# Earlier weight loads, scales behind the mixed rows, and retention's gates and transposes among its scores, in a token-mixer, retention and mixture-of-experts kernel

**Trace summary.** One profiled execution on the slowest core, in us unless ns is written; L12 is line 12 of the kernel. 1 busy time (PEld: TensorE's weight loads), 2 busy tenths in 40 slices (PEclk: granted clock), 3 DMA queues, 4 the chain that ended last, 5 costly groups with the idle time before them and its releaser, 6 DMA issues.

```text
span 844.1 us, 11018 instructions
## 1 busy us (share of the span) xinstructions
PE 656.8 (78%) x3188; PEld 417.5 (49%) x3188; DVE 477.8 (57%) x1467; ACT 280.3 (33%) x577; POOL 245.7 (29%) x190
## 2 busy tenths in 40 slices
PE   3699899899997868495598988989986858889600
PEld 1346657457486433142256666676665844344300
DVE  5444888897578333134555548867836883234306
ACT  1445263462417422131043252442442444223200
POOL 0102002031011657386122301301201116577720
PEclk9979999999899977678699999979977989567955
DMA  9990100101034899744790004100103428994469
GB/s 301 382 288 0 51 25 7 50 32 50 32 127 158 240 263 243 249 59 57 228 296 0 26 26 130 51 0 31 51 1 106 155 68 236 259 242 75 60 162 363
DMA packets 67932, 109.34 MB, mean 130 GB/s; under 512 B 7320, under 2 KB 46727, under 8 KB 67504
## 3 DMA queue, kind: packets, MB, share of 16 engines
q1 hardware_dynamic: 55184, 92.31, 34.0%
q0 software_dynamic: 11264, 12.31, 9.2%
q10 hardware_dynamic: 1440, 4.19, 1.3%
HBM read 77.35 MB, written 35.65 MB: 134 GB/s over the span
## 4 chain that ended last, share of the span: by engine, by line
PE 41%; DMA 17%; DVE 17%; issue 10%; DVEq 6%; POOL 4%; ACT 3%; POOLq 1%; ACTq 0%; SPq 0%
PE bank L778 12%; DMA acc<-arena,dst_ring 11%; PE bank L786 10%; PE bank L967 7%; DMA arena<-zrows,src_ring 4%; PE bank L1079 3%; DMA arena<-acc 2%; DVE firsts L1249 2%; POOL arena L458 2%; DVEq L1253 2%; POOL acc L464 2%; PE bank L1053 2%; PE bank L1046 1%; PE bank L1075 1%; PE bank L941 1%
## 5 line engine op out<-in xcount | busy, mean ns | idle before, releaser
L778 PE MATMUL bank<-arena,wregion 128*128 128x512 f32 x224 | 109.0, 646 | 14.4 <-DVE arena L1363 10.0
L786 PE MATMUL bank<-wregion,arena 128*128 128x256 f32 x512 | 114.2, 382 | 2.2 <-DVE arena L1336 2.2
L1431 DVE SCALAR_TENSOR_TENSOR arena<-arena,bank 64x96 f32<-64x96 f32 x128 | 40.1, 313 | 132.7 <-ACT arena L662 131.8
L464 POOL DMA_INDIRECT acc<-arena,dst_ring x64 | 94.9, 1482 | 55.6 <-DMA acc<-arena,dst_ring 32.1
L786 PEld LDWEIGHTS bank<-wregion,arena 128*128 128x128 f32 x512 | 97.4, 192 | 18.8 <-issue 3.3
L967 PE MATMUL bank<-wregion,arena 128*128 128x512 f32 x192 | 90.2, 621 | 6.0 <-ACT arena L676 6.0
L778 PEld LDWEIGHTS bank<-arena,wregion 128*128 128x128 f32 x224 | 45.7, 208 | 70.5 <-issue 53.3
L458 POOL DMA_INDIRECT arena<-zrows,src_ring x64 | 64.4, 1007 | 35.9 <-issue 24.2
L930 PE MATMUL bank<-ident_s,arena 128*128 128x128 f32 x128 | 33.2, 350 | 44.1 <-DMA arena<-zrows,src_ring 41.7
L967 PEld LDWEIGHTS bank<-wregion,arena 128*128 128x128 f32 x192 | 36.9, 198 | 49.6 <-issue 44.8
L523 POOL TENSOR_TENSOR arena<-arena 128x512 f32<-128x512 f32 x16 | 20.8, 1301 | 132.6 <-ACT arena L735 132.6
(11 more groups left out here) (186 smaller groups left out, 1096.4 us busy)
## 6 DMA issues: line engine op xcount, KB each, us to landing
wgu_ring<-w_gu SPq DMA_DIRECT2D x38, 384.0 KB, 5.9
arena<-w_gu SPq DMA_DIRECT2D x26, 384.0 KB, 6.7
acc<-zero SPq DMA_DIRECT2D x4, 2304.0 KB, 16.9
arena<-acc SPq DMA_DIRECT2D x18, 512.0 KB, 6.7
wdn_ring<-w_down SPq DMA_DIRECT2D x38, 192.0 KB, 6.4
zrows<-zW SPq DMA_DIRECT2D x8, 640.0 KB, 3.2
arena<-w_down SPq DMA_DIRECT2D x26, 192.0 KB, 7.2
acc<-ybuf SPq DMA_DIRECT2D x8, 512.0 KB, 3.0
```

Of the source, the lines that this page charges most:

```text
L464: pool.indirect_dma_start(a[:, :], bass.IndirectOffsetOnAxis(ap=dst_ring[0:USED, k:k + 1], axis=0), slot_out[0:USED, k, :], None, bounds_c ...
L778: last = pe.matmul(bank[:, dst + m, :], w[:, kb, at + m * P:at + (m + 1) * P], src[:, kb, :], start=(kb == 0), stop=(kb == KB - 1))
L786: last = pe.matmul(bank[:, dst + s // 2, (s % 2) * D:(s % 2 + 1) * D], lhs(s, kb), w[:, kb, :], start=(kb == 0), stop=(kb == blocks_in - 1))
L1431: last = dve.scalar_tensor_tensor(out=h2[rows, j % 2, :], in0=sg2[rows, j % 2, :], scalar=w, in1=bank[rows, 2 + j % 2, F:2 * F], op0=ALU.m ...
```

**Timings so far.**

| What | Before |
|---|---|
| median of 3 runs | 843.64 us |
| profiled execution, its span | 845.9 us, 844.1 us |
| TensorE matmuls / VectorE / ScalarE / GpSimd busy | 656.8 / 477.8 / 280.3 / 245.7 us |
| granted TensorE clock, mean | 0.862 |
| `L778` (products by feature): idle before, of it for VectorE's mixed rows of `L1363` | 14.4 us, 10.0 us |
| `w3` load (`L382`): issued at, issue to landing | 334.8 us, 16.7 us |
| chain of waits, scatters of layer 0: first begins, last ends | 290.03 us, 401.56 us |
| chain of waits, scatters of layer 1: first begins, last ends | 711.53 us, 814.26 us |
| the same, gathers issued at | 363.32, 366.43, 369.53, 372.63 us |

**Reference program.**

```python
# mixer, for each sequence (h: layer norm of x, hh: h shifted by one row)
x = x + sigmoid(r) * wkv(k, v) @ Wo.T
h = layer_norm(x); hh = time_shift(h)
x = x + sigmoid((h*cm_mr + hh*(1-cm_mr)) @ Wcr.T) * (silu((h*cm_mk + hh*(1-cm_mk)) @ Wkey.T) @ Wval.T)
# experts, used twice: 6 of 64 experts a token, an expert takes its first 48 tokens
scores = sigmoid(x @ gate_w); ids = grouped_topk(scores + bias)
y = segment_sum(down(silu(gate(rows)) * up(rows)) * w) + silu(x @ ws_gate) * (x @ ws_up) @ ws_down
# retention: q, k rotated; D: decay and causal mask
o = ((q * scale) @ k.T * D) @ v
out = (rms_norm(o) * silu(g)) @ Wo
```

**Modification.**

- Scales (mixer): `prep_scale` of the sequence before moves behind the first mixed rows (`cmix[:, 0]`).
- Loads: the last turn's expert weights get places that nothing else uses, and no longer wait for the shared expert's rows to be stored; those rows use two buffers (which are also the slots' outputs) and are stored from ScalarE's queue. `w3` is loaded in two parts, the larger one as soon as the mixer's last product is done, ahead of the first experts' weights, the rest when the shared expert's gate products of three sequences are done.
- Retention: for the steps with a sequence before, the gates of tiles 2 and 3 go behind the turning of q and k and behind the first scores; the next sequence's rows are turned ahead of the last tile's products, and ScalarE copies them there; the second mask comes before the next scales.
- Some semaphores are merged, and gates and products of the shared expert get a tile of their own.

```diff
+TURNED = (SEQS - 1) * KB * T
...
+        pair_temps = take(2 * KB * P + 4 * F + 2 * P)
+        slot_out = take(RING, D)
+
+        wgu_first = take(FIRST, 2 * KB * 2 * F)
+        wgu_last = take(RING, 2 * KB * 2 * F)
+        wdn_first = take(FIRST, 2 * D)
+        wdn_last = take(RING, 2 * D)
+        take = carve(pair_temps)
         xgT = take(2, KB, P)
         sg2 = take(2, F)
         h2 = take(2, F)
         h2T = take(2, P)
-        slot_out = take(RING, D)
-
-        wgu_first = take(FIRST, 2 * KB * 2 * F)
-        wdn_first = take(FIRST, 2 * D)
-        lasts = take(RING * (2 * KB * 2 * F + 2 * D))
-        take = carve(lasts)
-        wgu_last = take(RING, 2 * KB * 2 * F)
-        wdn_last = take(RING, 2 * D)
-        take = carve(lasts)
-        sh_gate = take(SEQS, SUB, F)
-        sh_prod = take(SEQS, SUB, F)
-        sh_out = take(SEQS, SUB, D)
-        sh_hT = take(2, T)
+        sh_hT = carve(pair_temps)(2, T)
+        sh_out = slot_out.rearrange("p (b s) d -> p b s d", s=SUB)
...
-        GATES, FIRST_GATES = ((0, 6), (1, 7), (2, 2), (3, 3)), ((2, 0), (3, 1), (0, 6), (1, 7))
+        GATES, FIRST_GATES = ((0, 6), (1, 7), (2, 7), (3, 5)), ((2, 0), (3, 1), (0, 6), (1, 7))
...
                 load_first(layer)
                 store_rows(SEQS - 1, SEQS * (layer + 1) - 1)
-                for b in range(SEQS):
-                    sp.wait_ge(S["sh_out_ready"], SEQS * layer + b + 1)
-                    sp.dma_start(seq_rows(acc[layer][1], b), sh_out[:, b]).then_inc(S["sh_stored"], 16)
-                sp.wait_ge(S["sh_stored"], 16 * SEQS * (layer + 1))
-                load_last(layer, range(RING))
+                load_last(layer, range(LAST_EARLY))
+                if layer == 0:
+                    sp.wait_ge(S["sh_gu_done"], SEQS - 1)
+                    sp.dma_start(wregion[:, 0:TURNED], w3[:, 0:TURNED]).then_inc(S["w3_loaded"], 16)
+                load_last(layer, range(LAST_EARLY, RING))
...
             sp.wait_ge(S["cr_done"], SEQS)
             load_turned(0)
+            sp.wait_ge(S["kv_done"], 2 * SEQS)
+            sp.dma_start(wregion[:, TURNED:], w3[:, TURNED:]).then_inc(S["w3_loaded"], 16)
             store_last(0)
             stream_pairs(0)
-            sp.dma_start(wregion[:], w3).then_inc(S["w3_loaded"], 16)
             scatters_over(0)
...
             def shared_rows(layer, b):
                 act.wait_ge(S["sh_down_done"], SEQS * layer + b + 1)
-                act.activation(sh_out[:, b], bank[:, SH_DOWN[b]:SH_DOWN[b] + 2, :].rearrange("p c (s d) -> p (c s) d", d=D),
+                if b >= 2:
+                    act.wait_ge(sh_stored[b % 2], 32 * layer + 16)
+                act.activation(sh_out[:, b % 2], bank[:, SH_DOWN[b]:SH_DOWN[b] + 2, :].rearrange("p c (s d) -> p (c s) d", d=D),
                                ACT.Copy).then_inc(S["sh_out_ready"], 1)
+                act.wait_ge(S["sh_out_ready"], SEQS * layer + b + 1)
+                act.dma_start(seq_rows(acc[layer][1], b), sh_out[:, b % 2]).then_inc(sh_stored[b % 2], 16)
...
+            def rows_turned(b):
+                for half in range(2):
+                    act.wait_ge(S["tw_done"], b * 2 + (half + 1))
+                    two = slice(half * T // 2, (half + 1) * T // 2)
+                    act.activation(wT[:, :, two], bank[:, half, :].rearrange("p (m t) -> p m t", m=KB), ACT.Copy)\
+                       .then_inc(S["wT_ready"], 1)
+
             def retention(b, now=True, prev=True, nxt=True):
-                if now:
-                    for half in range(2):
-                        act.wait_ge(S["tw_done"], b * 2 + (half + 1))
-                        two = slice(half * T // 2, (half + 1) * T // 2)
-                        act.activation(wT[:, :, two], bank[:, half, :].rearrange("p (m t) -> p m t", m=KB), ACT.Copy)\
-                           .then_inc(S["wT_ready"], 1)
+                if now and not prev:
+                    rows_turned(b)
...
-                    gates((2, 3))
                 elif prev:
                     fetch_sigmoid()
                     turned_in(b + SEQS, 1)
...
                 if now:
                     qk_in(range(SUB))
                 if prev and now:
+                    gates((2, 3))
                     act.wait_ge(S["sc_raw"], b)
                     act.wait_ge(S["scale_z_ready"], b + SEQS)
                     act.sem_inc(S["gated"], 1)
                     for s in range(SUB):
                         last = act.activation(sc[:, s], sc[:, s], ACT.Sigmoid, scale=scale_z[:, s:s + 1])
                     last.then_inc(S["sc_ready"], 1)
-                    rows_in(b + SEQS)
                 if now:
                     if not prev:
                         gates((2, 3))
                     for s in range(SUB):
+                        if s == 2 and prev:
+                            rows_in(b + SEQS)
+                        if s == SUB - 1 and nxt:
+                            rows_turned(b + 1)
                         act.wait_ge(S["ret_done"], b * SUB + (s + 1))
...
                     for halves in (range(2),) if prev else (range(0, 1), range(1, 2)):
-                        turn_halves(y2_next, 0, "y2n_ready", "tw_done", b * 2, halves)
+                        if not prev:
+                            turn_halves(y2_next, 0, "y2n_ready", "tw_done", b * 2, halves)
...
                         prep_router(b + SEQS, 1)
-                        for s, at in GATES[2:]:
-                            pe.wait_ge(S["v3_ready"], b * SUB + (s - 1))
-                            project(b, s, at, wg_s, "g_done")
...
                     turn_qk(range(SUB))
+                    if prev:
+                        project(b, *GATES[2], wg_s, "g_done")
...
                     pe.wait_ge(S["qkT_ready"], b * SUB + SUB)
-                    if prev:
-                        pe.wait_ge(S["gs_ready"], b * SUB + SUB)
                     scores(0)
-                    if not prev:
-                        for s, at in FIRST_GATES[2:]:
-                            project(b, s, at, wg_s, "g_done")
+                    for s, at in GATES[3:] if prev else FIRST_GATES[2:]:
+                        project(b, s, at, wg_s, "g_done")
                     for s in range(SUB):
                         pe.wait_ge(S["sm_ready"], b * SUB + (s + 1))
                         if s < SUB - 1:
                             scores(s + 1)
                         if s >= 2:
                             pe.wait_ge(S["sq_ready"], b * SUB + (s - 1))
+                        if s == 1 and prev:
+                            pe.wait_ge(S["gs_ready"], b * SUB + SUB)
+                        if s == SUB - 1 and nxt:
+                            turn_halves(y2_next, 0, "y2n_ready", "tw_done", b * 2 + 2)
                         if s:
                             pe.wait_ge(S["state_ready"], b * (SUB - 1) + s)
...
-                            if s == 0 and not prev:
-                                pe.wait_ge(S["gs_ready"], SUB)
+                            if s == 0:
+                                pe.wait_ge(S["gs_ready"], b * SUB + SUB - 1 if prev else SUB)
                             state_add(s)
...
                     prev_rows(1)
-                    prep_scale(b)
+                    if not now:
+                        prep_scale(b)
...
                                                  in1=hT[:, m, 0:T], op0=ALU.mult, op1=ALU.add).then_inc(S["cmix_ready"], 1)
+                    if prev:
+                        prep_scale(b)
                     shifted_mix(cmix, ((1, 9),), "cmix_ready")
...
+                shared_stored(dve, layer)
...
                     mask(0)
+                    mask(1)
                     if nxt:
                         next_scale(b + 1)
-                    mask(1)
```

More of the change, by code:

```diff
@@ L167, in build @@
         mvz = sb("mvz", [P, SUB, 2])
+        sh_halves = sb("sh_halves", [P, 2, SEQS - 1, SUB, F])
         scale_z = sb("scale_z", [P, SUB])
@@ L201, in build @@
         tokf = sb("tokf", [P, PAIRS])
-        empty = sb("empty", [P, PAIRS])
+        empty = var
         src_idx = sb("src_idx", [P, PAIRS], U32)
@@ L210, in build @@
             xhat_ready x_known xin_ready rows_ready taken t1_done hT_ready dT_ready mix_ready k_done v_done r_done
-            e2_ready sr_ready ie2_ready ek_ready s_ready
+            sr_ready ie2_ready ek_ready s_ready
             o_done x1_ready res_ready xhat2_ready t2_done h2T_ready cmix_ready kk_done kk_ready cr_done cr_ready kv_done
             y_raw t3_done zT_ready zt_stored zt_loaded scale_z_ready router_done sc_raw sc_ready sh_gu_done sh_up_ready
-            sh_prod_ready sh_turned sh_hT_ready sh_down_done sh_out_ready sh_stored m_ready mT_done wz_mean wz_ready w3_mean w3_centred mean_set
+            sh_prod_ready sh_turned sh_hT_ready sh_down_done sh_out_ready m_ready mT_done w_mean w_centred
             zw_ready zw_stored yb_stored spread_ready idx_ready tok_done
@@ L226, in build @@
```

(45 more changed lines are left out.)

**Estimate beforehand.** TensorE binds the mixer, GpSimd's serial gathers and scatters the expert phases, TensorE with VectorE's chain at step boundaries retention. Savings 6.5 + 19 - 2 + 5 = 28.5 us give 815 us, range 801 to 829.

**After the run.** New time over old: 0.9689, so faster.

The changed kernel takes 820.05 us (median of 4 runs, 818.62 to 823.13); the kernel before, beside it, 847.51 us (4 runs). The ratio is 0.9689, interval 0.9605 to 0.9773: faster, inside the range that was given. (Medians are over all runs; a ratio counts only those within 1.5% of the quickest of their kernel.) The parts are another matter.

The account below looks back on a forecast made before the run.

Parts of the forecast that it names:

- Mixer, forecast 6.5 us: Four-sequence mixer: TensorE's 2.94 us wait for mixed rows, behind the router's scales, shrinks by 2.2 us in three steps, 6.5 us.
- Earlier loads, inside the expert pairs forecast 14 and 5 us: Expert phases: weights loaded earlier no longer stretch gathers and first scatters, saving 14 us in layer 0, 5 in layer 1.
- Two buffers for the shared rows give back perhaps 1 us a layer: Shared expert's rows: two buffers, with a store awaited between, cost perhaps 1 us a layer.
- Retention, forecast 5 us: Retention: moved transposes and gates remove most of 4.6 and 4.0 us of waits, part reappearing elsewhere; 5 us counted.
- The waits for VectorE's normalised heads: Retention: some of the removed waiting was to reappear here; no separate size given.
- The strongest way to the other side: Early loads delay first gathers some 10 us, collision only shifts, VectorE binds retention: 832 us; within 2% 0.14, slower 0.02.

**Why the total was right and its parts were not.**

The change made the kernel 3.1% faster (820.05 us against 847.51) chiefly because TensorE no longer pauses in front of retention's scores, and its clock stays at 2.4 GHz behind them. With the retention part alone put back, the kernel took 837.27 us, 17.2 more; and the kernel before, given nothing but useless products to do in those pauses, fell to 835.14 us beside its own 848.96. The forecast was 815 us, in a range of 801 to 829: the total holds by luck, since one term three quarters too small and one almost wholly wrong cancelled.

**Mixer, forecast 6.5 us: measured 8.1 in the traces, the size about right for less than half the reason.** The router's row scales were to leave VectorE's path ahead of the mixed rows that TensorE waits for, at 2.2 us a step. The wait of 2.9 us did vanish, and three others (3.2 us for the next sequence's normalised rows, 1.6 for the first Silu, 1.6 still for a mixed row) took part of it back: TensorE's listed waits up to 250 us fell by only 2.9 us, from 36.4 to 33.5. The granted clock of the three steps rose from 0.97, 0.97 and 0.93 to 1.00, and most of the rest is that. Behind the pause, 24 products took 12.26 us before; after, 16 and 8 take 7.09 and 3.70. The scales were not tried alone, so this split rests on the two traces. The size is steadier: in the six traced kernels with the mixer part, whatever else they had, the first gather was issued between 267.9 and 268.7 us, in the two without it at 276.2 and 277.2.

**Earlier loads, inside the expert pairs forecast 14 and 5 us: met in size, but only behind a late start.** The stretch from first pair to last scatter fell by 13.1 and 5.2 us: the phase-3 load is out of the gather's way, and there is less traffic beside the first scatters. But the weights landed while the pairs waited, which is the next point. From the first gather, which was not late, to the last scatter layer 0 took 124.2 us where it had taken 125.4, and layer 1 120.6 where it had taken 117.3. With the last turn's weights and the smaller part of the phase-3 weights held until the shared rows were stored, the pairs started at once, their first scatters were slow again, and the same stretch took 118.5 us in layer 0: some 7 us is what the earlier loads are worth there in the better order.

**"Two buffers for the shared rows give back perhaps 1 us a layer": the step that failed.** They gave back 11.9 and 8.6 us, and the loads' gain with them: with the loads as before and the rest of the change in place, the kernel took 821.53 us, beside 820.05. A price of 1 us fits a store as short as before, a median of 3.1 us, although the same change puts the last turn's 4.6 MB and 1.5 MB of the phase-3 weights beside it in layer 0; it took 19.82 us. ScalarE cannot write the third block of rows before the first is stored, TensorE cannot start the pairs before ScalarE has written the last. With those loads held until the rows were stored, the store took 3.77 us, and the kernel 814.12, less than the change itself. That the store had a queue of its own did not help. The Trainium skill, "DMA: Bandwidth & Descriptors", section "Issuing engines are not separate DMA queues", states that DMAs started by ScalarE, SyncE or GpSimd run on the same 16 DMA engines and interleave; the traces agree (19.82 us beside those loads, 3.77 with them held back).

**Retention, forecast 5 us: measured 19.5 in the traces before and after, mis-sized because a pause was priced at its own length.** Gates in the waits on masks and transposes ahead of their use were to take away most of 4.0 and 4.6 us of waits. TensorE's idle time in retention did fall by 5.3 us, but chiefly ahead of the scores, where its listed waits went from 7.8 to 1.9 us; the projections' idle time only went from 6.0 to 5.4, as 2.8 us of waits for ScalarE's squares took the place of those for its copies. The waits for VectorE's normalised heads, which were to grow, fell from 6.8 to 6.0 us. The other 14.2 us are the same matmuls, faster. Before, pauses of 0.98 and 1.35 us in front of the scores were followed by a stretch to 572 us in which four matmuls took 2.02 us instead of 1.08, at a granted clock of 0.50; after, it is 1.00 in three steps of four. The 14.2 us are not a fixed price: in a quick run (832.0 us) with the retention part put back, retention took 10.6 us more than with the change, 5.6 of matmuls and 5.0 of idle time. The Trainium skill, "TensorE: Matmul & The Clock Gate", Part 1, puts it so: "the default state is throttled, and activity releases the throttle"; the granted clock, with its two levels, and the useless products that made the kernel faster agree. The page of before had the sign: in two of retention's slices, from 549 and from 612 us, TensorE is 80% busy or more at a granted clock of 7 tenths, each behind a slice with 9.

**Which half of the retention part.** With the transposes alone put back the kernel took 824.56 us (4.5 more), with the gates alone 825.85 in its four quickest runs of ten (5.8 more) and 837.93 over all ten (17.9 more); with both, 832.04 (12.0 more) and 837.27 (17.2 more), counted in the same two ways. The gates are what fill the pauses, and with them in place two of retention's steps that had 0.97 and 0.89 were granted 1.00 also with the transposes put back. By the quickest runs the two halves weigh about the same; over all runs putting back the gates alone costs as much as putting back both. How often a pause costs the clock is not settled: with the old order the same step took 60.17 us in one run and 63.00 in another, and the moments at which the clock falls were not traced to a cause beyond the pauses.

**The strongest way to the other side** was that the early loads delay the first gathers by some 10 us and only shift the collision. The gathers were not delayed, but the first pairs were, by 11.9 us in layer 0, through the store of the shared rows, and the collision did shift. That did not decide, as retention, which VectorE was to bind in that case, gained most of all: in the third step VectorE is busy for 47.5 of 56.0 us, TensorE for 52.3.

**What to carry to other kernels.**

Price a pause of a busy TensorE by what the granted clock does behind it, not by its length: compare the same matmuls on either side of it, and if they slow down, put any work that is ready there. When a load is moved earlier, look at every transfer it will now run beside, above all a store that a buffer waits for, and let the store go first. A sum that comes out right should still be taken apart by stages; here two large errors of opposite sign hid in it, and one of them showed 6 us more to be had.

**What the runs showed of the hardware that was not expected.**

Adding 24 matmuls (some 11 us of them) to the kernel before took 13.8 us off its median. Two pauses of 2.3 us together were followed by 5.4 us at a granted clock of 0.63 and 8.5 us at 0.50, and the drop is not certain: the same step of the old order was granted 0.89 in one trace and 0.94 in another, which fits the spread of the kernel before (838.52 to 851.76 in 13 runs) beside that of the change (818.62 to 823.13 in 4). A 512 KB store, 3.1 us in the median of the kernel before, took 19.82 us beside the early loads and 3.77 with them held back.
